# Early norm passes and an eighth filler at the start; sizes, square and maximum rearranged in the last stage

**Trace summary.** One profiled execution on the slowest core, in us unless ns is written; L12 is line 12 of the kernel. 1 busy time (PEld: TensorE's weight loads), 2 busy tenths in 40 slices (PEclk: granted clock), 3 DMA queues, 4 the chain that ended last, 5 costly groups with the idle time before them and its releaser, 6 DMA issues.

```text
span 90.6 us, 2054 instructions; the slowest of 8 cores (90.1 to 90.6 us)
## 1 busy us (share of the span) xinstructions
PE 82.6 (91%) x803; PEld 64.0 (71%) x803; DVE 57.1 (63%) x156; ACT 33.9 (37%) x84; POOL 17.6 (19%) x49
## 2 busy tenths in 40 slices
PE   5988989989988899999999999999998999969960
PEld 1577768678866697697699669967884999525250
DVE  0748049613866642286287779978788965586860
ACT  5120487433430414359506540512007684306200
POOL 6776305984000024000000000000000800000000
PEclk9999999999999999999999999999999998888888
DMA  1999889999999999999999999971000000000002
GB/s 51 139 317 299 266 289 300 310 303 357 342 317 320 354 302 319 326 326 298 331 347 322 326 362 309 362 266 65 0 0 0 11 0 0 0 0 0 4 0 58
DMA packets 4188, 18.79 MB, mean 207 GB/s; under 512 B 593, under 2 KB 978, under 8 KB 3026
## 3 DMA queue, kind: packets, MB, share of 16 engines
q1 hardware_dynamic: 4034, 18.59, 64.7%
q10 hardware_dynamic: 144, 0.07, 0.3%
HBM read 18.52 MB, written 0.13 MB: 206 GB/s over the span
## 4 chain that ended last, share of the span: by engine, by line
PE 71%; DVE 14%; DMA 4%; issue 4%; ACT 3%; DVEq 0%; SPq 0%
PE ps L347 33%; PE ps L571 6%; PE ps L644 5%; DMA w_emb<-in_w_emb 4%; PE ps L624 4%; PE ps L560 3%; PE ps L580 2%; PE ps L422 2%; PE ps L525 2%; PE ps L353 2%; PE ps L550 2%; PE ps L440 2%; PE ps L497 1%; ACT vblk L697 1%; PE ps L503 1%
## 5 line engine op out<-in xcount | busy, mean ns | idle before, releaser
L347 PE MATMUL ps<-xmT,w_qkv_g 128*128 128x128 f32 x112 | 13.3, 277 | 0.0
L347 PEld LDWEIGHTS ps<-xmT,w_qkv_g 128*128 128x128 f32 x112 | 12.9, 192 | 0.1
L353 PE MATMUL ps<-warm 128*128 128x512 bf16 x36 | 11.2, 461 | 1.1 <-POOL eps L264 1.1
L353 PEld LDWEIGHTS ps<-warm 128*128 128x128 bf16 x36 | 4.0, 115 | 5.7 <-issue 4.0
L764 ACT ACTIVATE kh<-ps,pack 128x128 f32<-128x128 f32 x16 | 4.6, 368 | 8.8 <-PE ps L347 6.8
L347 PE MATMUL ps<-w_qkv_g,xmT 128*128 128x512 f32 x16 | 7.6, 599 | 0.0
L336 POOL TENSOR_TENSOR xc<-mod,late 128x256 f32<-128x256 f32 x1 | 0.7, 727 | 32.9 <-DVE mod L1081 32.9
L571 PE MATMUL ps<-w_out,aT 128*128 128x256 f32 x24 | 5.9, 388 | 0.0
L963 DVE TENSOR_TENSOR qh<-ps,pack 128x512 f32<-128x512 f32 x4 | 2.8, 692 | 3.8 <-PE ps L347 3.8
L571 PEld LDWEIGHTS ps<-w_out,aT 128*128 128x128 f32 x24 | 4.4, 190 | 1.0 <-issue 0.5
L992 DVE STREAM_TRANSPOSE hpT<-hpr 32x128 f32<-32x128 f32 x16 | 4.8, 303 | 0.3
(11 more groups left out here) (203 smaller groups left out, 164.1 us busy)
## 6 DMA issues: line engine op xcount, KB each, us to landing
w_qkv_g<-in_w_qkv SPq DMA_DIRECT2D x4, 1536.0 KB, 26.5
w_out<-in_w_out SPq DMA_DIRECT2D x2, 1024.0 KB, 33.3
w_ff<-in_w_ff SPq DMA_DIRECT2D x2, 1024.0 KB, 38.8
wgu<-in_w_gate_up SPq DMA_DIRECT2D x1, 1408.0 KB, 24.7
ada_w<-in_ada_w SPq DMA_DIRECT2D x2, 512.0 KB, 10.4
rows<-in_rows SPq DMA_DIRECT2D x1, 768.0 KB, 12.9
wdn<-in_w_down SPq DMA_DIRECT2D x1, 768.0 KB, 33.8
late<-in_late SPq DMA_DIRECT2D x1, 640.0 KB, 40.5
```

The lines of the kernel that those rows point to most:

```text
L347: last = mm(dst, w, m, start=(k == 0), stop=(k == len(pairs) - 1))
L353: mm(ps[:, b, :], warm[:, :], warm[:, :].unsqueeze(1).broadcast_to([P, 4, P]), start=True, stop=True)
```

**Old kernel.**

| what | value |
|---|---|
| time, median of 3 runs | 92.93 us (91.79, 92.93, 92.98) |
| span of the profiled execution | 90.6 us (cores: 90.1 to 90.6) |
| PE busy | 82.6 us (91%) |
| DVE busy | 57.1 us (63%) |
| ACT busy | 33.9 us (37%) |
| chain that ended last, by engine | PE 71%, DVE 14%, DMA 4%, issue 4%, ACT 3% |
| TensorE granted clock, mean | 0.963 to 0.967 |

**Task.**

```python
# first block, per token (x: 32 x 32 x 256)
scale, shift = jnp.split(emb @ W_emb + b_emb, 2, axis=-1)
xn = _rms_norm(x, g_norm) * (1.0 + scale) + shift
qkv = xn @ W_qkv
...
# last feed-forward (F = 704)
def activation_quant(x):
    scale = 127.0 / jnp.clip(jnp.max(jnp.abs(x), axis=-1, keepdims=True), 1e-05, None)
    return jnp.clip(jnp.round(x * scale), -128, 127) / scale
...
x_norm = rmsnorm(x, norm_weight)
gate_up = bitlinear(x_norm, w_gate_up)          # activation_quant(x) @ weight_quant(w)
gate, up = jnp.split(gate_up, 2, axis=-1)
hidden = jnp.square(jax.nn.relu(gate)) * up
return bitlinear(hidden, w_down)
```

**Modification.** At the start, the passes that multiply x by g_norm and rstd0 are made for both blocks ahead of the modulation sums, and eight fillers run instead of seven. In the last stage the parts are 384 and 320 columns instead of 352 and 352. ScalarE takes the size and, for the second part, the sign of up, and squares the second part; VectorE squares the first. The maximum over the sizes is taken in the pass that multiplies, part by part, with 1/127 as its factor; the floor enters as the first value. The first part is then multiplied again with the signed up out of PSUM; the second part gets its sign in its last pass.

```diff
--- before.py
+++ after.py
@@ -32,8 +32,10 @@
 FF = 1024
 KF = FF // P
 F = 704
-FH = F // 2
 KB = (F + P - 1) // P
+HB = KB // 2
+SPLIT = (slice(0, HB * P), slice(HB * P, F))
+RELU0, SIZE0, SIZE1, SQUARE1, SIGN1, INV127 = range(1, 7)
 ROUND = 12582912.0
 NEG = -1e30
 LEAST = 1e-5
@@ -148,7 +150,7 @@
         xc = sb("xc", [P, D])
         emb_room = w_emb[:, :, :, :, :].rearrange("p m c k n -> p (m c k n)")
         z, squares, res, y_gated = (emb_room[:, j * D:(j + 1) * D] for j in range(4))
-        q8 = sb("q8", [P, 12])
+        q8 = sb("q8", [P, 14])
         hmax2 = sb("hmax2", [P, 2])
         xq, xqT = sb("xq", [P, D], BF16), sb("xqT", [P, KD, N], BF16)
         quant_room = w_qkv[0][:, :, :, :].rearrange("p k c n -> p (k c n)").bitcast(BF16)
@@ -158,7 +160,8 @@
         sizes_room = [qkv1_room.bitcast(BF16)[:, 0:2 * F], qkv1_room.bitcast(BF16)[:, 2 * F:4 * F],
                       emb_room.bitcast(BF16)[:, 0:KB * D].rearrange("p (k n) -> p k n", k=KB)]
         qkv2_room = w_qkv2[:, :, :, :].rearrange("p c k n -> p (c k n)")
-        rg, hid = qkv2_room[:, 0:F], qkv2_room[:, F:2 * F + 1]
+        rg, hid = qkv2_room[:, 0:F], qkv2_room[:, F:2 * F]
+        up_size, up_sign = qkv1_room[:, 0:F], qkv1_room[:, F:F + F - HB * P]
         quant_used = KD * 2 * F + KB * D
         hq = quant_room[:, quant_used:quant_used + KB * P]
         hqT = quant_room[:, quant_used + KB * P:quant_used + 2 * KB * P].rearrange("p (k n) -> p k n", k=KB)
@@ -199,8 +202,7 @@
         HF_BANKS = (0, 1, 2, 3, 6, 7)
         hf_ps, y4_ps = [bank(HF_BANKS[m % 6], cols=N) for m in range(KF)], [bank(4, cols=P), bank(5, cols=P)]
         xqT_ps = bank(5, cols=KD * N // 2).bitcast(BF16)
-        gu_ps = [bank(c, cols=FH) for c in range(4)]
-        HB = KB // 2
+        gu_ps = [bank(c, cols=SPLIT[c % 2].stop - SPLIT[c % 2].start) for c in range(4)]
         hqT_ps = [bank(b, cols=HB * N // 2).bitcast(BF16).rearrange("p (k n) -> p k n", k=HB) for b in (6, 4)]
         down_ps = [bank(7, cols=P), bank(5, cols=P)]
         COLS = [slice(c * P, (c + 1) * P) for c in range(D // P)]
@@ -353,7 +355,7 @@
                     mm(ps[:, b, :], warm[:, :], warm[:, :].unsqueeze(1).broadcast_to([P, 4, P]), start=True, stop=True)
 
             pe.wait_ge(sem("consts_set"), WARM_SET)
-            keep_warm(7, 7)
+            keep_warm(8, 7)
 
             pe.wait_ge(sem("consts_set"), ONES_SET)
             pe.wait_ge(sem("xsq_made"), 1)
@@ -653,8 +655,9 @@
             pe.wait_ge(sem("wq_made"), 3)
             pe.wait_ge(sem("xqT_kept"), 1)
             for c in range(4):
-                accumulate(gu_ps[c], [(xqT[:, k, :], wguq[:, k, c * FH:(c + 1) * FH]) for k in range(KD)]
-                           ).then_inc(sem("gu_made"), 1)
+                first = c // 2 * F
+                cols = slice(first + SPLIT[c % 2].start, first + SPLIT[c % 2].stop)
+                accumulate(gu_ps[c], [(xqT[:, k, :], wguq[:, k, cols]) for k in range(KD)]).then_inc(sem("gu_made"), 1)
             keep_warm(12, 7)
             pe.wait_ge(sem("zeros_set"), 2)
             for j in range(2):
@@ -809,14 +812,18 @@
             act.wait_ge(sem("ss3_eps"), 1)
             f(q8[:, 0:1], q8[:, 0:1], ACT.Sqrt, bias=q8[:, 9:10], scale=LEAST ** 2 / D).then_inc(sem("std3_made"), 1)
             act.wait_ge(sem("gu_made"), 1)
-            f(rg[:, 0:FH], gu_ps[0], ACT.Relu).then_inc(sem("relu_made"), 1)
-            act.wait_ge(sem("relu_made"), 1)
-            f(rg[:, 0:FH], rg[:, 0:FH], ACT.Square).then_inc(sem("relu_squared"), 1)
+            f(rg[:, SPLIT[0]], gu_ps[0], ACT.Relu).then_inc(sem("hidden_parts"), 1)
+            for j in range(2):
+                act.wait_ge(sem("gu_made"), 3 + j)
+                f(up_size[:, SPLIT[j]], gu_ps[2 + j], ACT.Abs).then_inc(sem("hidden_parts"), 1)
             act.wait_ge(sem("second_relu"), 1)
-            f(rg[:, FH:F], rg[:, FH:F], ACT.Square).then_inc(sem("relu_squared"), 1)
+            f(rg[:, SPLIT[1]], rg[:, SPLIT[1]], ACT.Square).then_inc(sem("hidden_parts"), 1)
+            f(up_sign, gu_ps[3], ACT.Sign).then_inc(sem("hidden_parts"), 1)
             act.wait_ge(sem("consts_set"), ROUND_SET)
             act.wait_ge(sem("hinv_made"), 1)
-            f(hid[:, HB * P:F], hid[:, HB * P:F], ACT.Identity, bias=round_to[:, :], scale=q8[:, 3:4]).then_inc(sem("h_scaled1"), 1)
+            f(q8[:, 12:13], q8[:, 3:4], ACT.Copy, scale=127.0).then_inc(sem("hidden_parts"), 1)
+            act.wait_ge(sem("hidden_parts"), INV127)
+            f(hid[:, SPLIT[1]], hid[:, SPLIT[1]], ACT.Identity, bias=round_to[:, :], scale=q8[:, 12:13]).then_inc(sem("h_scaled1"), 1)
             act.wait_ge(sem("result"), 2)
             act.dma_start(out[:, COLS[1]], res[:, COLS[1]]).then_inc(sem("stored"), 16)
 
@@ -840,15 +847,16 @@
 
             mark("b_scale_made", V.tensor_scalar(b_scale[:, :], b_emb[:, 0:KD], 1.0, None, ALU.add).then_inc(sem("vector_steps"), 1))
             dve.wait_ge(sem("vector_steps"), at["b_scale_made"])
+            dve.wait_ge(sem("rstd0_made"), 1)
             for k in range(KD):
+                mark(f"xn_rms{k}", V.scalar_tensor_tensor(xn[:, k, :], xT[:, k, :], g_norm[:, k:k + 1], rstd0[:, :], ALU.mult, ALU.mult
+                                                          ).then_inc(sem("vector_steps"), 1))
+            for k in range(KD):
+                dve.wait_ge(sem("vector_steps"), at[f"xn_rms{k}"])
                 dve.wait_ge(sem("mod1_made"), 2 * k + 1)
-                mark("xn_scaled", V.scalar_tensor_tensor(xn[:, k, :], mod_ps[k][0], b_scale[:, k:k + 1], xT[:, k, :], ALU.add, ALU.mult
+                mark("xn_scaled", V.scalar_tensor_tensor(xn[:, k, :], mod_ps[k][0], b_scale[:, k:k + 1], xn[:, k, :], ALU.add, ALU.mult
                                                          ).then_inc(sem("vector_steps"), 1))
                 dve.wait_ge(sem("vector_steps"), at["xn_scaled"])
-                dve.wait_ge(sem("rstd0_made"), 1)
-                mark("xn_rms", V.scalar_tensor_tensor(xn[:, k, :], xn[:, k, :], g_norm[:, k:k + 1], rstd0[:, :], ALU.mult, ALU.mult
-                                                      ).then_inc(sem("vector_steps"), 1))
-                dve.wait_ge(sem("vector_steps"), at["xn_rms"])
                 dve.wait_ge(sem("mod1_made"), 2 * k + 2)
                 V.scalar_tensor_tensor(xn[:, k, :], mod_ps[k][1], b_emb[:, KD + k:KD + k + 1], xn[:, k, :], ALU.add, ALU.add
                                        ).then_inc(sem("xn_made"), 1)
@@ -1083,8 +1091,8 @@
             for step in range(3):
                 quantise(2, step)
             dve.wait_ge(sem("mod_kept_gate2"), 1)
-            S_STD, S_ZMAX, S_MAX, S_INV, S_RSTD, S_STEP, S_CUBE, S_LEAST, S_HALF, S_EPS = range(10)
-            col = [q8[:, j:j + 1] for j in range(10)]
+            S_STD, S_ZMAX, S_MAX, S_INV, S_RSTD, S_STEP, S_CUBE, S_LEAST, S_HALF, S_EPS, S_FLOOR, S_FIRST = range(12)
+            col = [q8[:, j:j + 1] for j in range(12)]
             dve.wait_ge(sem("xc_biased"), 1)
             for c in gated(y4_ps, "y4_made", gate2, xc, "xc"):
                 dve.wait_ge(sem("xc_made"), c + 1)
@@ -1118,35 +1126,35 @@
             dve.wait_ge(sem("vector_steps"), at["xstep3_made"])
             mark("cube_inv", V.reciprocal(col[S_LEAST], col[S_CUBE]).then_inc(sem("vector_steps"), 1))
             dve.wait_ge(sem("vector_steps"), at["cube_inv"])
-            mark("least_made", V.tensor_scalar(hid[:, F:F + 1], col[S_LEAST], 1e-5, None, ALU.mult).then_inc(sem("vector_steps"), 1))
-
-            first, second = slice(0, FH), slice(FH, F)
+            mark("least_made", V.tensor_scalar(col[S_FLOOR], col[S_LEAST], 1e-5 / 127.0, None, ALU.mult).then_inc(sem("vector_steps"), 1))
+
             dve.wait_ge(sem("gu_made"), 2)
-            V.tensor_scalar(rg[:, second], gu_ps[1], 0.0, None, ALU.max).then_inc(sem("second_relu"), 1)
-            for j, half in enumerate((first, second)):
-                dve.wait_ge(sem("gu_made"), 3 + j)
-                dve.wait_ge(sem("relu_squared"), 1 + j)
-                mark(f"hid_made{j}", V.tensor_tensor(hid[:, half], gu_ps[2 + j], rg[:, half], ALU.mult).then_inc(sem("vector_steps"), 1))
-            dve.wait_ge(sem("vector_steps"), at["hid_made0"])
-            dve.wait_ge(sem("vector_steps"), at["hid_made1"])
+            V.tensor_scalar(rg[:, SPLIT[1]], gu_ps[1], 0.0, None, ALU.max).then_inc(sem("second_relu"), 1)
+            dve.wait_ge(sem("hidden_parts"), RELU0)
+            mark("first_squared", V.tensor_tensor(rg[:, SPLIT[0]], rg[:, SPLIT[0]], rg[:, SPLIT[0]], ALU.mult).then_inc(sem("vector_steps"), 1))
+
+
             dve.wait_ge(sem("vector_steps"), at["least_made"])
-            mark("hmax_made", V.tensor_reduce(hmax2[:, 0:1], hid[:, 0:F + 1], AX.X, ALU.max, apply_absolute_value=True).then_inc(sem("vector_steps"), 1))
+            dve.wait_ge(sem("vector_steps"), at["first_squared"])
+            dve.wait_ge(sem("hidden_parts"), SIZE0)
```

(28 more changed lines are left out.)

**After the run.** New time over old: 0.992, so faster.

| | before | after |
|---|---|---|
| median | 92.56 us (16 runs, lowest 91.69) | 91.60 us (16 runs, lowest 91.19) |
| ratio | | 0.992 (0.9893 to 0.9947) |
| profiled execution: time, span | span 90.6 us | 91.77 us, span 90.0 us |
| spans of the cores | 90.1 to 90.6 us | 88.0 to 90.0 us |

The account below looks back on a forecast made before the run. The prediction took the kernel as bound by a serial chain at both ends. Start 0.25 us plus last stage 0.35 us net gave 0.6 us off 92.93, so 92.3 us; range 91.3 to 93.2.

Parts of the forecast that it names:

- Last stage, the reciprocal 0.65 us earlier: Last stage: with a 0.45 us multiply-and-maximum pass behind ScalarE's work, the reciprocal starts at about 84.3 instead of 85.0 us.
- Last stage, 0.30 us given back (0.65 less 0.35): Behind the reciprocal: first part multiplied again, about 0.6 against 0.42 us; second part's last pass about 0.25 longer; net gain 0.35.
- Start, one pass of 0.38 us off the path: Second block at the start: rms passes need only rstd0, so one pass with its gap, 0.38 us, leaves the path.
- Start, the rms passes just end before they hurt: Start, on VectorE: the early rms passes, 0.35 us each, would end just before they delay the path.
- Start, the eighth filler costs 0.1 us, or wins by an earlier upper clock: Start, TensorE: 0.45 us filler, mostly absorbed by the 0.34 us w_emb wait, loses 0.1; reaching the upper clock sooner wins more.
- The rest of the kernel is unmoved: Everything outside the start and the last stage: no change in time claimed.
- The rival, a fused pass as dear as its halves (0.9 us per part) and a filler at full cost: 93.4 us: Both ends: last stage loses 0.4 us; filler delays the start by 0.45 for 0.38 won; no separate chance given.

**Why the prediction was right.**

It foretold 0.6 us off (92.93 to 92.3), within 2%. Measured: 0.74 us off by the ratio (interval 0.49 to 0.99), 91.60 us. The main cause is a shorter chain in two places that add up. In the last stage the time from the gate and up sums to the first result pass fell from 5.04 to 4.70 us on the cores at a clock of 0.81 there, and from 5.12 to 4.77 at 1.0; it rests on the pass that multiplies and takes the maximum at once, without which the new last stage took 6.07 us. At the start 0.27 us of VectorE work left the path behind the modulation sums (the products of the conditioning with w_emb that scale and shift the first norm). 0.34 and 0.27 make 0.61 us, inside the interval. With the start alone the kernel ran at 0.9973 of the time before (0.9925 to 1.0021), with the last stage alone at 0.9963 (0.9914 to 1.0011); the product, 0.9936, is within the interval of the whole. Either interval includes 1, so these times do not show the two shares; the spans do. Averaged over the cores of all executions that enter the ratios, the span fell by 0.21 us with the start alone (0.14 to 0.29), by 0.36 with the last stage alone (0.29 to 0.44), and by 0.65 with both and seven fillers (0.58 to 0.71), all on one chip where the granted clock was near 1.0 before and after. So the gain does not need the higher clock that one die had in the profile of the changed kernel; whether that clock added to the 0.74 us is not shown.

The total owes something to luck: within both parts the prediction was off by terms that offset each other.

- **Last stage, the reciprocal 0.65 us earlier.** Right, slightly large: 0.53 us on core 0 (2.20 to 1.67 us after the sums), 0.61 at the clock of 1.0. The pass was put at 0.45 us and took 0.55 for 320 columns. When it could begin was right in time, 1.08 us behind the sums, but for another reason: the prediction let it wait for ScalarE, whose square was ready 0.19 us sooner (83.46), and it waited for VectorE's own first fused pass (82.98 to 83.60), which the sum leaves out. With multiplication and maximum in separate passes the reciprocal came 1.30 us later and the kernel took 1.0101 of the time before (1.0033 to 1.0169); 0.50 us of the 1.30 are two one-column passes which join the maxima.
- **Last stage, 0.30 us given back (0.65 less 0.35).** Right in kind, large in size: 0.20 us on core 0 (2.84 to 3.04 us), 0.25 at 1.0. The two longer passes that the prediction names, 0.18 and 0.25 us, add up to 0.43 and would have left 0.22 net, not 0.35; its figure does not follow from its terms. With both sign passes replaced by plain ones only 0.17 us came back, since ScalarE's scaling of the second part, behind a 0.20 us pass that makes 127 times the reciprocal, is ready almost as late. The two errors cancel, which is luck: net 0.35 foretold, 0.33 to 0.35 measured.
- **Start, one pass of 0.38 us off the path.** The term was too large: 0.27 us. The prediction compared passes with passes; behind the first sum two passes were indeed left of three, but the last of them waits for the second sum. Last sum to xn, median of the cores: 0.73 us before, 0.72 with the old order put back, 0.46 with the new. That this 0.27 comes so near the 0.25 foretold is luck too, 0.38 less a cost of 0.1 that did not come.
- **Start, the rms passes just end before they hurt.** Missed on two of the eight cores. Where the sums came early the VectorE passes ran back to back and xn ended 0.92 us (core 0) and 0.69 us (core 5) behind the last sum; on core 0 the first rms pass began at 6.04 us, 0.37 us after its input rstd0 was made.
- **Start, the eighth filler costs 0.1 us, or wins by an earlier upper clock.** The cost does not show, though the filler itself took 0.42 or 0.43 us on five cores of the changed kernel (3.59 or 3.60 us for eight, 3.17 for seven) and 0.17 to 0.25 on the other three. With seven fillers the changed kernel ran at 0.9918 of the time before (0.9876 to 0.9961) against 0.992 with eight, and xn ended at 8.26 us against 8.23 in the kernel with the new start alone. The first eight modulation matmuls took 1.06 to 2.04 us by core before, 1.13 to 1.79 in the changed kernel. When the clock rises differs as much between cores of one kernel as between kernels: in the trace's record it reached 1.0 at 4.18 to 6.96 us before, at 4.01 to 6.83 in the changed kernel and at 3.72 to 6.73 in the changed kernel with seven fillers. So the 0.71 us that core 0 won there (1.84 to 1.13) is no effect of the filler that these runs show. By the Trainium skill, page "TensorE: Matmul & The Clock Gate", Part 1, the number of slow matmuls at the start differs from run to run of one kernel; the spread over the cores, 1.06 to 2.04 us for the same eight matmuls, agrees.
- **The rest of the kernel is unmoved.** True of its durations (first scores to the end of the gate and up sums: 69.91 to 69.96 us on cores 0 to 3 before, 69.89 to 70.02 on cores 1 to 3 after), but not all of the start reaches it. On core 0 the first scores began 0.80 us sooner and 0.27 us was left behind the ada matmuls (the modulation sums of the transformer block), which waited 1.08 us for weights still loading. One other core of the eight waited there (0.5 us) and lost nothing, since the attention output that the next matmuls need was as late. The prediction did not look at when those weights land. Whether an earlier place for that load would give the 0.53 us back to core 0 was not tried.
- **The rival, a fused pass as dear as its halves (0.9 us per part) and a filler at full cost: 93.4 us.** Neither held: the fused passes took 0.62 and 0.55 us, and the filler's cost does not show.

**What to carry to other kernels.**

Where a chain alternates between engines on a small tile, count the passes behind the last arriving input, not the busy time: a fused multiply-and-maximum that starts on part one while part two is still being prepared was worth 1.3 us over the split form here (0.5 of it for two one-column passes saved), and moving a pass ahead of a late sum is worth only the time until the next input is due. Before a start-up gain is counted in full, look at the next loads on the way: TensorE arriving 0.8 us sooner met weights that had not landed. Fillers are to be judged over all cores and with their number changed alone, since the time at which the clock rises varied by 2.8 us over the cores of one kernel, and a filler took 0.17 to 0.43 us.

**What the runs showed of the hardware.**

- VectorE's early passes could not start when their input was ready. In the changed kernel's timeline of the start, rstd0 ends at 5.67 us and the rms passes start at 6.04. A pass over two columns (3.73) took 2.22 us and ended at 5.95, just behind GpSimd's fill of vblk (3.97 + 1.95 = 5.92); the three short passes behind it, the last of which the rms passes wait for, ended at 5.94 to 5.96 too. A one-column pass took 0.15 us in the last stage of the kernel before. The Trainium skill, page "SBUF — State Buffer", section "SBUF: two separate sides", describes a pair of ports that VectorE and GpSimd lock in turn for a whole instruction; the trace agrees in that the VectorE passes end as the fill does. That the fill holds them up is argued from this and not shown: what moving it would give was not tried.
- A multiply-and-maximum pass over fp32 in SBUF took 0.62 us for 384 columns and 0.55 for 320, some 0.07 us more than a multiplication alone (0.55 or 0.56, and 0.48); the row of 0.08 us that reads the accumulator lies inside the pass. The Trainium skill, page "VectorE: DVE Perf Modes", section "The TRN2 errata", gives (N+151)/0.96 ns for an fp32 tensor_tensor, an estimate of 0.56 and 0.49 us for these two; the multiplications agree.
- TensorE's granted clock of 0.81 in the last stage costs 0.2 us there: in the changed kernel the gate and up sums took 1.60 us on core 0 against 1.35 on core 4 (clock 1.0), but 4.71 against 4.77 us passed from their end to the result. From the start of the sums that is 6.31 against 6.12 us. Over the whole kernel die 0, with this clock from 74 us on, had a span of 89.8 us against 88.9.
